# Hybrid layer on eight cores: 38 small matrix products added on TensorE in the state-space stage

## The chip, the cores and the metric

The kernel runs on one Trainium2 chip with 8 cores in one launch. The metric is device time in microseconds (us) of the slowest core. Each core has TensorE (PE, with its weight loads shown apart as PEld), VectorE (DVE), ScalarE (ACT), GpSimd (POOL) and SyncE (SP), which issues DMAs. The engines run their own queues in order and wait for each other through semaphores.

## The reference

Four residual blocks on x of 4 x 1024 x 128, float32; each gets the layer norm of x: attention with relu scores, a mixture of experts, a state-space block, and the same mixture of experts again. The change lies in the state-space block:

```python
xs = silu(conv(x @ in_w.T) + conv_b)             # 256 channels
delta = softplus(xs @ wd1.T @ wd2.T + wd2_b)
A = -exp(A_log)                                  # 256 x 16
Bm = xs @ wb.T; Cm = xs @ wc.T                   # 16 columns each
h = exp(d_l[:, :, None] * A) * h + (d_l * x_l)[:, :, None] * b_l[:, None, :]   # one step
y_l = einsum('ben,bn->be', h, c_l)
y = (y + xs * W_D) * silu(skip)
return resid + y @ out_w.T
```

## The kernel before

Two cores share a batch element of 1024 tokens. Each core puts out one half (512 tokens, "own"), and works through the other half only for the state that it hands over. Channels lie on the partitions in two tiles of 128 (index e, `MT = 2`); the 16 states are handled one at a time. `UNITS` lists 32 pairs (half, state): units 0 to 15 are the earlier half, of which only the end state (`carry`) is wanted, 16 to 31 are the own half.

A unit of the own half (i = 16 + n) runs like this, with the engines' queues written out by hand in `run`:

- ACT, `decay` (L1439): exp of delta times A, one for each e. The first decays go to PSUM (`psD`, three banks), later ones to SBUF in the place of `suffix` and `dx`.
- The feed, delta * x * B. For unit 16 DVE makes it (`feed_on_dve`, L1359) from dx and a row of B that PE spreads over the partitions (`own_spread`, `spread_row`, L1549); for unit 17 POOL does (L1229). For units 18 to 31 ACT multiplies the turned dx (tokens on partitions) with a column of B (`scale_feed`, L1448, four instructions each, two buffers), and PE turns it back into `psF[e]` (`turn_feed`, L1592).
- DVE, `scan` (L1510), one for each e, adds to the semaphore `walked`. The earlier half has `shrink` (L1496) instead.
- POOL multiplies the state with C (`multiply_out`, L1377); for the last unit DVE does (L1514). PE adds the products up over n into `psY[e]` with the identity (L1643). PE turns feeds `TURN_AHEAD = 3` states ahead of these sums. At n = `SKIP_AT` = 1 it also computes the skip branch (L1631).

What PE does between the two halves, in the order of its queue: the z product for delta (`raise_z`, L1188); `columns` (L1571), 16 products of only 16 columns of data that give the columns of B on the tokens, into `psX[0]`; a wait for `own_ready`, which ACT raises when it has copied these columns (L1470, put before decay 26 in ACT's order); xs times W_D into `psY[e]` (L1618, with start, so it overwrites the banks `psX[0]` and `psX[1]`); `own_spread(0)` (L1549) into `psB`; `turn_dx` (L1582), eight transposes behind waits for `delta_ready` and `dx_ready`, into `psF`. Then comes the loop over n, which begins with `turn_feed` of unit 18. ACT copies the turned dx (L1475) before decay 33 and scales the first feed after decay 35.

`delta_ready` counts DVE's `make_delta` (L1209, before unit 11), two for each half; `dx_ready` counts DVE's `feed_own` (L1236, before unit 14); `dve_feed` counts the six feeds that DVE makes, the sixth for unit 16.

A float32 product with 512 columns of data is two instructions in the trace, a float32 transpose one.

Of the kernel before, what the change touches and what calls it, by code (L numbers as in the profile page):

```python
# [15 lines left out]
P = 128  # L16
TB = S // P
HALF = S // 2
HALVES = S // HALF
# [10 lines left out]
MT = ME // P  # L30
# [975 lines left out]

SSM_RING, ROWS, PARTS_OUT, LAG = 4, 4, 3, 1
WARM_OWN = 0
BANKS = 3  # L1010
PAD = 4
SOFT_STEPS = MT + 2
# [4 lines left out]
OWN = OWN_AT[0]  # L1017
# [26 lines left out]
EARLY_SPREADS = [i for i in range(OWN) if FEED_BY[i] == "dve"]  # L1044
OWN_SPREADS = [n for n in range(MN) if FEED_BY[OWN + n] == "dve"]
# [9 lines left out]
class StateSpace:  # L1055
# [237 lines left out]
    def run(self):  # L1293

        nc, k, xs, xT, halves = self.nc, self.k, self.xs, self.xT, self.halves
        delta, dx, feed, suffix = self.delta, self.dx, self.feed, self.suffix
        with ExitStack() as ctx:
# [9 lines left out]
            psD, psX = [pb(f"psD{j}") for j in range(BANKS)], [pb(f"psX{j}") for j in range(5)]  # L1307
            psT, psC, psL, psZ = psX[0], psX[1:3], psX[1], psX[2:4]
            psY, psF, psB, psOut, psK = psX[0:2], psX[2:4], psX[4], psD[0:2], psD[1:3]
# [9 lines left out]
            decay_ready, dve_feed, pool_feed = sem("decay_ready"), sem("dve_feed"), self.pool_feed  # L1319
            walked, carried, pool_out, dve_out, summed = sem("walked"), sem("carried"), sem("pool_out"), sem("dve_out"), sem("summed")  # L1320
# [225 lines left out]
            def _(pe):  # L1546
# [11 lines left out]
                def early_spreads(stage):  # L1558
                    for q in range(len(EARLY_SPREADS)):
                        if SPREAD_AT[q] == stage:  # L1560
                            early_spread(q)

                def own_spread(q):
                    pe.wait_ge(dve_feed, FEED_PLACE[OWN_AT[OWN_SPREADS[q - 1]]] + 1 if q else len(EARLY_SPREADS))
                    spread_row(MR + OWN_SPREADS[q], own, psB)

                def columns():

                    for t in self.tiles[own]:
                        for e in range(MT):  # L1570
                            mm = pe.matmul(psX[0][:, (t - CT) * MN:(t - CT + 1) * MN], xs[:, e, t * P:(t + 1) * P], k.w_low[:, e, MR:MR + MN],  # L1571
                                           start=(e == 0), stop=(e == MT - 1))
                    mm.then_inc(own_turned, 1)

                def turn_dx():

                    pe.wait_ge(self.delta_ready, HALVES * MT)
                    pe.wait_ge(self.dx_ready, HALVES * MT)
                    for t in range(CT):
                        for e in range(MT):  # L1580
                            at = (t * MT + e) * P % HALF
                            mm = pe.transpose(psF[t * DX_PARTS // CT][:, at:at + P], dx[:, e, HALF + t * P:HALF + (t + 1) * P], k.ident[:, :])  # L1582
                        if t % (CT // DX_PARTS) == CT // DX_PARTS - 1:
                            mm.then_inc(own_turned, 1)
# [10 lines left out]
                pe.wait_ge(k.ssm_weights_loaded, k.ssm_weights_total)  # L1595
                pe.wait_ge(self.low_ready, 1)
                early_spreads("first")
                for _ in range(WARM_OWN):
                    pe.matmul(psX[1][:, :], k.ident_b[:, :], k.spread[:, 0:HALF // P], start=True, stop=True)
                early_spreads("turn")  # L1600
                self.turn(pe, own, psT)
                early_spreads("convolve")
# [9 lines left out]
                early_spreads("last")  # L1612

                columns()
                pe.wait_ge(k.w_d_ready, 1)
                pe.wait_ge(own_ready, COLUMNS)
                for e in range(MT):
                    pe.matmul(psY[e][:, :], k.w_d_diag[:, e], xs[:, e, halves[own]], start=True, stop=False)  # L1618
                own_spread(0)
                turn_dx()  # L1620
                q = 1
                for n in range(MN):
                    while q < len(OWN_SPREADS) and OWN_SPREADS[q] <= n + 2:
# [164 lines left out]
```

## Time and profile before

| | us |
|---|---|
| median of 3 runs | 337.93 (337.73 to 338.08) |
| the profiled execution, its own time | 338.3 |
| span of its slowest core (core 7) | 336.5 |
| spans of all cores | 334.0 to 336.5 |
| PE busy, core 7 | 298.0 (89%) |
| DVE busy | 236.1 (70%) |
| ACT busy | 215.5 (64%) |
| POOL busy | 148.0 (44%) |

The span is the time from the first to the last instruction of a core; 1.8 us lie around it. Of core 7's span, attention and the first expert stage take some 200 us, the state space proper about 200 to 296, and the second expert stage the rest. PEclk in the profile is the TensorE clock that the chip granted, as a share of 2.4 GHz: 1.00 is that, 0.50 is 1.2 GHz. In the rows below, a timeline row gives start, length, engine, line, operation, what is written and read, and the count of instructions merged; in brackets stands the idle time before it and what ended it. A row of the view by windows gives the stretch, its length, then busy us (and instructions) of PE, PEld, DVE, ACT and POOL, then the granted clock, the share of the DMA engines and GB/s.

### The profile page before, as it was taken

To read this page: it belongs to the slowest core of one execution; us is meant where nothing else is said; L and a number is where in the kernel's file an instruction comes from. 1 tells how busy PE (TensorE), PEld (TensorE's weight loads), DVE (VectorE), ACT (ScalarE), POOL (GpSimd) and SP (SyncE) were. 2 spreads that over 40 slices of the span, in tenths; PEclk is the share of its full clock that TensorE was granted. 3 is DMA by queue.
4 is the path that set the end of the run, shared out by engine and by line. 5 is a ranking of instruction groups with operands and counts; after the bars stand their busy time and mean duration, and the time that the engine had idled before them with its cause. 6 is when DMAs were issued, how large, how long until landed. Compare 5 with 4: busy or idle time off the path is not lost. (4 is left out here: it accounts for less than half of the span.)

```text
span 336.5 us, 5070 instructions; the slowest of 8 cores (334.0 to 336.5 us)
## 1 busy us (share of the span) xinstructions
PE 298.0 (89%) x1565; PEld 147.1 (44%) x1565; DVE 236.1 (70%) x492; ACT 215.5 (64%) x401; POOL 148.0 (44%) x122
## 2 busy tenths in 40 slices
PE   7999999999999997989889976984839999988995
PEld 3532222222324224657656542332335555456673
DVE  4587868768777782797563158967895999766564
ACT  1368677876888794534443282999797999502652
POOL 3100007992140000764384142997667998410661
PEclk9999999999999999999999995798567999999998
DMA  5033329440000000000000040264303353000001
GB/s 141 0 93 105 97 50 283 104 117 2 2 0 2 0 3 1 1 2 0 0 2 0 1 118 15 64 109 110 102 16 79 76 112 94 0 2 0 1 2 31
DMA packets 15772, 16.29 MB, mean 48 GB/s; under 512 B 4225, under 2 KB 9922, under 8 KB 15746
## 3 DMA queue, kind: packets, MB, share of 16 engines
q1 hardware_dynamic: 15026, 15.31, 17.9%
q10 hardware_dynamic: 720, 0.66, 0.8%
q8 instruction: 13, 0.21, 0.3%
q14 instruction: 13, 0.11, 0.1%
HBM read 11.90 MB, written 0.39 MB: 37 GB/s over the span
## 5 line engine op out<-in xcount | busy, mean ns | idle before, releaser
L289 ACT ACTIVATE att_w<-att_scores 128x512 f32<-128x512 f32 x151 | 80.0, 609 | 21.9 <-PE att_scores L455 21.6
L371 DVE TENSOR_SCALAR att_w<-att_scores 128x512 f32<-128x512 f32 x105 | 68.3, 687 | 21.7 <-PE att_scores L455 19.4
L823 POOL TENSOR_TENSOR ffn_hidden_low<-ffn_hidden,ffn_hidden_high 128x512 fp32r<-128x512 f32 (+1 forms) x30 | 37.3, 1251 | 83.9 <-ACT ffn_hidden_high L857 83.9
L467 PE MATMUL att_psO<-att_w,att_v_in 128*32 128x512 f32 x512 | 70.7, 604 | 3.3 <-issue 3.3
L1377 POOL TENSOR_TENSOR ssm_part<-ssm_state,ssm_c_all 128x1024 f32<-128x1024 f32 x15 | 35.4, 2363 | 9.7 <-DVE ssm_state L1510 7.3
L455 PEld LDWEIGHTS att_scores<-att_q,att_k 32*128 32x128 f32 x256 | 13.0, 181 | 53.7 <-issue 52.7
L894 DVE TENSOR_TENSOR ffn_silu<-ffn_silu,ffn_psC 128x512 f32<-128x512 f32 (+1 forms) x26 | 16.7, 644 | 25.3 <-PE ffn_psC L950 23.3
L455 PE MATMUL att_scores<-att_q,att_k 32*128 32x512 f32 x256 | 33.7, 495 | 0.8 <-ACT att_v_in L282 0.4
L849 ACT ACTIVATE ffn_silu<-ffn_psP 128x512 f32<-128x512 f32 (+1 forms) x32 | 18.2, 574 | 23.5 <-PE ffn_psP L692 23.4
L1643 PE MATMUL ssm_psX<-ssm_part,ident 128*128 128x512 f32 x60 | 31.7, 623 | 0.0
L1229 POOL TENSOR_TENSOR ssm_feed<-ssm_dx,ssm_b_all 128x1024 f32<-128x1024 f32 x12 | 28.1, 2365 | 3.9 <-DVE ssm_feed L1496 2.5
L857 ACT CAST ffn_hidden_high<-ffn_hidden 128x512 fp32r<-128x512 f32 (+1 forms) x32 | 18.9, 593 | 11.3 <-DVE ffn_hidden L899 10.3
L1448 ACT ACTIVATE ssm_scaled<-ssm_dx_turned,ssm_b_columns 128x256 f32<-128x256 f32 x56 | 23.8, 495 | 2.0 <-PE ssm_psX L1592 2.0
L1592 PEld LDWEIGHTS ssm_psX<-ident,ssm_scaled 128*128 128x128 f32 x112 | 14.9, 153 | 21.5 <-issue 11.1
L1592 PE MATMUL ssm_psX<-ident,ssm_scaled 128*128 128x128 f32 x112 | 18.7, 296 | 6.1 <-ACT ssm_scaled L1448 6.0
L899 DVE TENSOR_TENSOR ffn_hidden<-ffn_silu,ffn_psG 128x512 f32<-128x512 f32 (+1 forms) x32 | 20.8, 653 | 4.2 <-PE ffn_psG L692 3.4
L1496 DVE SCALAR_TENSOR_TENSOR ssm_feed<-ssm_psD,ssm_feed 128x512 f32<-128x512 f32 x32 | 20.3, 685 | 4.6 <-ACT ssm_psD L1439 4.6
L1439 ACT ACTIVATE ssm_psD<-ssm_suffix,neg_a 128x512 f32<-128x512 f32 x32 | 20.4, 680 | 4.9 <-PEq L744 3.1
L467 PEld LDWEIGHTS att_psO<-att_w,att_v_in 128*32 128x32 f32 x512 | 11.9, 108 | 21.1 <-issue 11.8
L252 POOL TENSOR_TENSOR xn<-xn,b_out 128x1024 f32<-128x1024 f32 x1 | 2.4, 2383 | 41.7 <-DMA part_rows<-in_part_rows 41.7
L1510 DVE TENSOR_TENSOR_SCAN ssm_state<-ssm_suffix,ssm_carry,ssm_psX 128x512 f32<-128x512 f32 x14 | 17.8, 1278 | 3.1 <-PE ssm_psX L1592 2.8
L1510 DVE TENSOR_TENSOR_SCAN ssm_state<-ssm_dx,ssm_carry,ssm_psX 128x512 f32<-128x512 f32 x14 | 17.9, 1279 | 2.3 <-PE ssm_psX L1592 1.8
(248 smaller groups left out, 524.5 us busy)
## 6 DMA issues: line engine op xcount, KB each, us to landing
ssm_c_all<-bc_rows SPq DMA_DIRECT2D x16, 256.0 KB, 4.2
ssm_b_all<-bc_rows SPq DMA_DIRECT2D x12, 256.0 KB, 4.9
att_k<-att_two_terms SPq DMA_DIRECT2D x28, 64.0 KB, 2.1
att_q<-att_two_terms SPq DMA_DIRECT2D x28, 64.0 KB, 2.1
w<-in_fc SPq DMA_DIRECT2D x1, 1024.0 KB, 8.7
x<-in_x SPq DMA_DIRECT2D x2, 256.0 KB, 5.1
w<-in_fc SPq DMA_DIRECT2D x1, 512.0 KB, 6.2
conv_w<-in_conv_w SPq DMA_DIRECT2D x1, 512.0 KB
```

Of the source, the lines that this page charges most:

```text
L289: act.activation(w[:, u % W_RING, j], scores[u % RING][:, halves[j]], ACT.Relu, scale=SCALE).then_inc(act_relu, 1)
L371: dve.tensor_scalar(w[:, u % W_RING, j], scores[u % RING][:, halves[j]], SCALE, 0.0, ALU.mult, ALU.max).then_inc(dve_relu, 1)
L455: pe.matmul(scores[u % RING][:, halves[j]], qk["k"][r, g, kt * P:(kt + 1) * P], qk["q"][r, g, halves[half]], start=True, stop=True).then_i ...
L467: mm = pe.matmul(psO[j * STRIP:(j + 1) * STRIP, :], v_in[:, kt, (g * HG + j) * VW:(g * HG + j) * VW + STRIP], w[:, (2 * m + j // 2) % W_RI ...
L823: eng.tensor_tensor(hidden_low[:, n % RING_H, cols], hidden[:, n % RING_H, cols], hidden_high[:, n % RING_H, cols].bitcast(F32), ALU.subtr ...
L899: dve.tensor_tensor(hidden[:, n % RING_H, cols], silu[:, s % 2, cols], psG[s % 2][:, cols], ALU.mult).then_inc(hidden_ready, 1)
L1229: pool.tensor_tensor(self.feed[:, i % SSM_RING], self.dx[:, :, cols], b, ALU.mult).then_inc(self.pool_feed, 1)
L1377: pool.tensor_tensor(part_place(n), state[:, OWN_AT[n] % SSM_RING], c, ALU.mult).then_inc(pool_out, 1)
L1448: ins = act.mul(scaled[:, place % 2, t], dx_turned[:, t], b_columns[:, t, n:n + 1])
L1510: dve.tensor_tensor_scan(state[:, i % SSM_RING, e], decay_place(i, e)[0], made, carry[:, n, e:e + 1], ALU.mult, ALU.add).then_inc(walked, 1)
L1592: mm = pe.transpose(psF[e][:, t * P:(t + 1) * P], scaled[:, place % 2, t, e * P:(e + 1) * P], k.ident[:, :])
L1643: mm = pe.matmul(psY[e][:, :], k.ident[:, :], part_place(n)[:, e], start=False, stop=(n == MN - 1))
```

## The change

At two places PE gets products whose result nobody reads. A helper `warm(bank, products)` issues `products` matrix products of the bf16 identity with 512 columns of a bf16 constant (`k.spread`) into a PSUM bank. Behind `columns` 12 go into `psX[1]`, then PE waits for the first of the two own deltas, then 8 more; then the old order goes on with the wait for ACT's copy. Behind `turn_dx` PE waits for DVE's sixth feed (which has read `psB`), 10 products go into `psB`, then PE waits for the first scan of the own half, then 8 more. An unused loop (its count `WARM_OWN` was 0) goes. Nothing else changes: the outputs and all other instructions are the same.

```diff
-WARM_OWN = 0
+
+WARM_COLUMNS, WARM_DELTA, WARM_TURNED, WARM_WALKED = 12, 8, 10, 8
@@ the queue of PE
+                def warm(bank, products):
+                    for _ in range(products):
+                        pe.matmul(bank[:, :], k.ident_b[:, :], k.spread[:, 0:HALF // P], start=True, stop=True)
+
@@
                 early_spreads("first")
-                for _ in range(WARM_OWN):
-                    pe.matmul(psX[1][:, :], k.ident_b[:, :], k.spread[:, 0:HALF // P], start=True, stop=True)
                 early_spreads("turn")
@@
                 columns()
+
+                warm(psX[1], WARM_COLUMNS)
+                pe.wait_ge(self.delta_ready, (HALVES - 1) * MT + 1)
+                warm(psX[1], WARM_DELTA)
                 pe.wait_ge(k.w_d_ready, 1)
                 pe.wait_ge(own_ready, COLUMNS)
                 for e in range(MT):
                     pe.matmul(psY[e][:, :], k.w_d_diag[:, e], xs[:, e, halves[own]], start=True, stop=False)
                 own_spread(0)
                 turn_dx()
+
+                pe.wait_ge(dve_feed, len(EARLY_SPREADS) + len(OWN_SPREADS))
+                warm(psB, WARM_TURNED)
+                pe.wait_ge(walked, OWN * MT + 1)
+                warm(psB, WARM_WALKED)
                 q = 1
```

## Rows read from the trace of the kernel before

**Rows 1.** The profile page: its first line and the granted clock in 40 slices.
```profile
span 336.5 us, 5070 instructions; the slowest of 8 cores (334.0 to 336.5 us)
...
PEclk9999999999999999999999995798567999999998
```

**Rows 2.** The view of cores: span and mean granted clock of core 6.
```profile
core 6: 335.4 us, clock 0.959
```

**Rows 3.** Timeline of PE, core 7 (start, length, line, count, idle before).
```profile
228.66 1.86 PE L1571 MATMUL ssm_psX<-w_low,ssm_xs 128*128 128x16 f32 x16
...
236.38 3.75 PE L1618 MATMUL ssm_psX<-ssm_xs,w_d_diag 128*128 128x512 f32 x4 [5.86 <-ACT ssm_b_columns L1470]
...
239.93 1.92 PE L1549 MATMUL ssm_psX<-low,ident 96*128 96x512 f32 x2
...
241.64 1.49 PE L1582 MATMUL ssm_psX<-ident,ssm_dx 128*128 128x128 f32 x8
...
248.27 1.97 PE L1592 MATMUL ssm_psX<-ident,ssm_scaled 128*128 128x128 f32 x8 [5.15 <-ACT ssm_scaled L1448]
...
257.96 0.60 PE L1592 MATMUL ssm_psX<-ident,ssm_scaled 128*128 128x128 f32 x4
...
258.40 1.02 PE L1643 MATMUL ssm_psX<-ssm_part,ident 128*128 128x512 f32 x2
...
259.26 0.60 PE L1592 MATMUL ssm_psX<-ident,ssm_scaled 128*128 128x128 f32 x4
```

**Rows 4.** Timeline of ACT, core 7.
```profile
242.72 1.08 ACT L1475 COPY ssm_dx_turned<-ssm_psX 128x512 f32<-128x512 f32 x2 [1.14 <-PE ssm_psX L1582]
...
246.52 1.70 ACT L1448 ACTIVATE ssm_scaled<-ssm_dx_turned,ssm_b_columns 128x256 f32<-128x256 f32 x4
...
249.35 1.70 ACT L1448 ACTIVATE ssm_scaled<-ssm_dx_turned,ssm_b_columns 128x256 f32<-128x256 f32 x4
...
259.90 1.72 ACT L1448 ACTIVATE ssm_scaled<-ssm_dx_turned,ssm_b_columns 128x256 f32<-128x256 f32 x4 [1.95 <-PE ssm_psX L1592]
```

**Rows 5.** Timeline of DVE, core 7.
```profile
233.42 1.28 DVE L1209 SCALAR_TENSOR_TENSOR ssm_delta<-ssm_psX,ssm_soft 128x512 f32<-128x512 f32 x2
...
238.28 1.29 DVE L1236 TENSOR_TENSOR ssm_dx<-ssm_delta,ssm_xs 128x512 f32<-128x512 f32 x2
...
241.98 1.22 DVE L1359 TENSOR_TENSOR ssm_feed<-ssm_dx,ssm_psX 128x1024 f32<-128x1024 f32 x1 [1.19 <-PE ssm_psX L1549]
...
244.51 4.81 DVE L1510 TENSOR_TENSOR_SCAN ssm_state<-ssm_psD,ssm_carry,ssm_feed 128x512 f32<-128x512 f32 x4
...
258.70 2.58 DVE L1510 TENSOR_TENSOR_SCAN ssm_state<-ssm_suffix,ssm_carry,ssm_psX 128x512 f32<-128x512 f32 x2 [2.53 <-PE ssm_psX L1592]
```

**Rows 6.** View by windows, core 7: busy time of engines, granted clock, DMA.
```profile
231.00:234.00 3.00, 0.00 (x0) 0.00 (x0) 1.20 (x4) 2.97 (x6) 2.24 (x2) 0.72 0.33 75
...
243.00:246.00 3.00, 0.12 (x2) 0.00 (x0) 2.91 (x7) 2.21 (x5) 0.00 (x0) 0.99 0.01 3
...
249.00:252.00 3.00, 2.13 (x10) 1.73 (x9) 2.77 (x3) 3.00 (x7) 2.75 (x2) 0.50 0.10 23
```

**Rows 7.** Timeline of DVE, core 6.
```profile
241.78 1.22 DVE L1359 TENSOR_TENSOR ssm_feed<-ssm_dx,ssm_psX 128x1024 f32<-128x1024 f32 x1 [0.42 <-PE ssm_psX L1549]
```

**Rows 8.** Timeline of ACT, core 6.
```profile
258.89 1.71 ACT L1448 ACTIVATE ssm_scaled<-ssm_dx_turned,ssm_b_columns 128x256 f32<-128x256 f32 x4 [1.20 <-PE ssm_psX L1592]
```

**Rows 9.** View by windows, core 6, the same columns.
```profile
239.00:242.00 3.00, 3.00 (x9) 1.44 (x9) 2.58 (x7) 1.99 (x4) 1.73 (x1) 0.71 0.50 167
...
243.50:246.00 2.50, 0.00 (x0) 0.00 (x0) 2.41 (x6) 1.61 (x3) 0.00 (x0) 1.00 0.00 0
```

**Rows 10.** Timeline of PE, core 7: the end of the stage and after.
```profile
288.95 4.46 PE L1643 MATMUL ssm_psX<-ssm_part,ident 128*128 128x512 f32 x10
...
298.37 4.04 PE L976 MATMUL ffn_psC<-spread,ident_b 128*128 128x512 bf16 x18 [1.20 <-PEq L1297]
```

**Rows 11.** The page's groups of instructions: POOL's products with C.
```profile
L1377 POOL TENSOR_TENSOR ssm_part<-ssm_state,ssm_c_all 128x1024 f32<-128x1024 f32 x15 | 35.4, 2363 | 9.7 <-DVE ssm_state L1510 7.3
```

## The prediction

> **What bounds the kernel now.** I read first the page, whose chain of work covers only the last 40 us (all in the second expert stage), so for the state space the waits have to be followed engine by engine. The granted clock in 40 slices is 9 (full speed) but for slices 25 to 30, about 202 to 255 us [rows 1]. The change lies at the end of that dip. The PE timeline shows why the dip has several parts: PE finishes the columns of B at 228.66 + 1.86 = 230.5 and idles 5.9 us until ACT has copied them (236.38); it works till 243.1 and idles again 5.15 us until ACT has scaled the first feed (248.27) [rows 3]. The windows show the clock at full speed before each idle stretch, falling inside 231 to 234 with PE at zero, back at 0.99 in 243 to 246 with PE idle, and at 0.50 again in 249 to 252, just when the products return [rows 6]. 0.50 is the lower level, 1.2 GHz; 1.00 is 2.4 GHz.
>
> Three engines meet in this stage. A unit of the own half costs DVE two scans, 4.81 / 2 = 2.4 to 2.6 us; ACT four multiplications and two decays, 249.35 - 246.52 = 2.83 us [rows 4, 5]; and PE at full clock two turns (0.44 each) and two products with the identity (0.86 each), 2.6 us [rows 3]. At half clock PE needs 5.2 and becomes the bound. That is visible as three waits on core 7: DVE waits 1.19 us for the spread of B (its feed at 241.98) and 2.53 us for turned feeds before 258.70 [rows 5]; ACT waits 1.14 us for the turned dx (242.72) and 1.95 us for the double buffer of scaled feeds, freed by PE (259.90) [rows 4]. With PE at full clock ACT is the slowest, at 2.83 a unit, so what ends the stage earlier is what moves ACT's row of 14 scaled feeds; DVE's 2.53 overlaps it and must not be added.
>
> **The change, part by part.** It adds 38 products, bf16, 128 columns of weights and 512 of data. The same product stands in the trace at L976: 18 start-to-end in 4.04 us, of which one takes 0.38, so (4.04 - 0.38) / 17 = 0.215 us each at full clock [rows 10], 0.43 at half.
>
> Behind the columns: 12 products run 230.5 to 233.1. Then a wait for the first delta, which DVE has made about 234.1 (two in 1.28 from 233.42 [rows 5]); 8 products, to 235.8. L1618 starts at 236.38 as before, for ACT's copy sets it, so the cost is nil while the clock is full (0.6 us to spare). At half clock the 8 would end at 234.1 + 3.4 = 237.5, 1.1 late. Behind the new wait on PE are queued only L1618, the own spread and the turn of dx, none of which can start before 236.38. No DMA and no queue of SP or POOL is touched.
>
> What it gives there: L1618 (four instructions) takes 4 x 0.43 instead of 3.75, to 238.1; the spread at L1549 0.86 instead of 1.7, to 239.0. The spread then no longer keeps DVE: its feed starts at 240.8 instead of 241.98 (gain 1.19). The turn of dx waits for dx (238.28 + 1.29 = 239.6) and ends about 240.5 instead of 243.1; ACT's copy at 242.72 can start at 241.6. Then both first scans (244.51) come 1.19 earlier, 243.3, and ACT's first scaled feed, which comes 2.01 behind the start of the scans because its ring slot waits for one, at 245.33 instead of 246.52.
>
> Behind the turn of dx: wait for DVE's feed, end 241.9; 10 products to 244.1; wait for the first scan (243.3 + 1.3 = 244.6); 8 products to 246.35. The first scaled feed is ready at 245.33 + 1.70 = 247.05, so the cost is again nil at full clock (0.7 to spare). At half clock throughout they would end 241.9 + 4.3 + 3.4 = 249.6 and delay the first turn by 2.6.
>
> What it gives there, if the clock stays full: PE's order from the second turn is turn, product, turn, product, four skip products (4 x 0.43), turn, product, turn. From 249.9 (second scaled feed 245.33 + 2.83 + 1.70) these take 4 x 0.44 + 3 x 0.86 + 1.72 = 6.1, to 256.0. ACT wants the fifth scaled feed at 245.33 + 4 x 2.83 = 256.65, where it now begins at 259.90. So its wait of 1.95 goes too, with 0.65 to spare. Gain of core 7: 1.19 + 1.95 = 3.14, say 3.2 (259.90 - 256.65 = 3.25). Next is ACT's own pace. POOL with 2.36 a unit is not the bound [rows 11]. The tail hangs on PE: ten products 4.46 us from 288.95, behind the last turn, which waits for ACT's last scaled feed [rows 10]; so the end moves with ACT, one to one.
>
> **Other cores.** The time is the slowest core's. Core 6 ends at 335.4 [rows 2], but it reached this stage late (L1618 about 0.6 us behind core 7) and lost less: 0.42 in DVE's feed [rows 7] and 1.20 at ACT [rows 8], 1.6 in all, because its clock was back before 242 (0.71 in 239 to 242) and held through 243.5 to 246 with PE idle [rows 9]. Core 7 would end at 336.5 - 3.2 = 333.3, core 6 at 335.4 - 1.6 = 333.8. Core 6 becomes the slowest: 336.5 - 333.8 = 2.7 is the gain of the kernel at full clock.
>
> **The remaining hole.** After the first turn (247.05 to 247.9) PE still idles 2.0 us, to 249.9, and the two holes around the products (0.6 and 0.7) lie just ahead; nothing in the change fills them. Whether the clock holds over that is the unknown of this forecast. From below: core 6 held it with PE idle all of 243.5 to 246 [rows 9], cost 0. From above: in 231 to 234 it fell within 3 us of idleness [rows 6], cost as follows. The nearest stretch at half clock with PE at work is core 6's: taken up about 237.0, and 0.71 as the mean of 239 to 242 puts the rise at 240.7 [rows 9], so 3.8 us. Half speed for 3.8 us costs 1.9 us of PE's work, less the 0.65 spare and a little idleness: 1.1 us at ACT. It needs to happen on one late core only, of eight whose falls lie at different places, so I take it as the likelier: slowest core 333.8 + 1.1 = 334.9, gain 1.6.
>
> Many products of the stretch from 240 to 250 are transposes. Core 6 held full clock from 240.7 past 246 with little but eight of them in it [rows 9]. The Trainium skill, "TensorE: Matmul & The Clock Gate", Part 4, says that the full clock "doesn't engage for transpose-mode", which does not count as busy in the same way; the trace of core 6 speaks rather against it. By that rule the clock could also fall at about 242, between dx and the first warm products, as a case of its own below.
>
> **The rivals, their prices and chances.** The profiled execution is 338.3 us with a span of 336.5; the median of the runs is 337.93. Gains are taken off the median.
> Forecast, 0.42: one more fall near 250 on a late core, gain 1.6: 336.3.
> A, 0.27: the clock holds everywhere, gain 2.7: 335.2.
> B, 0.13: it also falls about 242 (this is what the page's rule above would make of it). From the row, the products are then half-speed for 3.8 us, which is 1.9 late; 0.7 is to spare ahead of the first turn, and DVE has work until 248.1, so only about 0.6 of it reaches ACT or DVE, beside the later fall: 336.3 + 0.6 = 336.9.
> C, 0.10: the products do not keep the clock, they only fill time, and the falls come as now: 337.9. For it speaks that the change has two waits in which PE idles (1.0 and 1.4 us) and that the columns, 16-column products, are hardly work; against it that in 298 to 302 these same bf16 products run at full clock after 1.2 us of idleness (slices of 9 in [rows 1], 0.215 us each [rows 10]).
> D, 0.07: slower. The clock falls in front of each part and the products run at half speed. 8 of them delay L1618 by 1.1, which is then itself slow; the second lot delays the first turn by 2.6: 337.9 + 3.7 = 341.6 at worst, and 339.0 if only the first happens. It decides at one point: if the clock is at half when the 8 products behind delta begin (234.1), their end passes 236.38.
> 0.01 is left for the rest.
>
> **Numbers.** Predicted 336.3. The range 334.9 to 337.3 takes in the forecast, A and B, 0.82, with 0.3 of error in the schedule at the lower end. A run tells differences over about 0.2% (0.7 us) from none: faster 0.83 (forecast, A, B and a trace), same 0.10 (C), slower 0.07 (D).
>
> **What would show it.** PE's timeline: L1618 in about 1.9 us from an unchanged start; DVE's feed L1359 without a wait for L1549; ACT's L1475 without a wait and its first L1448 1.2 us earlier; the wait of 1.95 gone or under 1.1; the granted clock 1.00 in 231 to 249 on all cores; core 6's or another late core's fall near 250. The forecast is wrong if L1618 starts later than ACT's copy allows, if the first turn waits for products and not for ACT, or if the scans stay behind PE with the clock full.

## The result and the profile after

The changed kernel runs in 336.38 us (median of 4 runs, 336.26 to 336.51), the kernel before in 337.83 beside it. The ratio is 0.9958, with a 95% interval of 0.9941 to 0.9976: faster by 0.4%, 1.4 us. Forecast were 336.3 and a gain of 1.6. In all that follows a median takes in every execution, a ratio leaves out those in which the cores of a die show a lower granted clock and take some 4 to 10% longer.

The page of the changed kernel, its first line and the granted clock in 40 slices:

```profile
span 334.5 us, 5137 instructions; the slowest of 8 cores (332.1 to 334.5 us)
...
PEclk9999999999999999999999995799998999999999
```

Against [rows 1] the dip of slices 28 to 31 (counted from 1) is gone, but for an 8 in slice 31 (about 251 to 259 us). The view of cores (span, mean granted clock) shows two groups:

```profile
core 0: 332.2 us, clock 0.971
core 1: 334.1 us, clock 0.974
core 2: 334.5 us, clock 0.980
```

Cores 3, 4 and 6 are like core 0 (332.1 or 332.2), cores 5 and 7 like core 1 (334.1). PE's timeline on core 2, the slowest now, answers to [rows 3]:

```profile
228.88 1.86 PE L1572 MATMUL ssm_psX<-w_low,ssm_xs 128*128 128x16 f32 x16
230.80 2.54 PE L1578 MATMUL ssm_psX<-spread,ident_b 128*128 128x512 bf16 x11
234.37 1.90 PE L1578 MATMUL ssm_psX<-spread,ident_b 128*128 128x512 bf16 x8 [1.03 <-DVE ssm_delta L1210]
236.59 1.96 PE L1625 MATMUL ssm_psX<-ssm_xs,w_d_diag 128*128 128x512 f32 x4 [0.32 <-ACT ssm_b_columns L1471]
238.38 1.02 PE L1550 MATMUL ssm_psX<-low,ident 96*128 96x512 f32 x2
239.92 1.06 PE L1587 MATMUL ssm_psX<-ident,ssm_dx 128*128 128x128 f32 x8 [0.52 <-DVE ssm_dx L1237]
242.19 2.33 PE L1578 MATMUL ssm_psX<-spread,ident_b 128*128 128x512 bf16 x10 [1.20 <-DVE ssm_feed L1360]
244.78 1.90 PE L1578 MATMUL ssm_psX<-spread,ident_b 128*128 128x512 bf16 x7 [0.27 <-DVE ssm_state L1511]
247.19 1.09 PE L1597 MATMUL ssm_psX<-ident,ssm_scaled 128*128 128x128 f32 x8 [0.51 <-ACT ssm_scaled L1449]
250.02 1.12 PE L1597 MATMUL ssm_psX<-ident,ssm_scaled 128*128 128x128 f32 x4 [1.73 <-ACT ssm_scaled L1449]
```

The product with W_D (L1618 before, L1625 now) still waits for ACT's copy and takes 1.96 us instead of 3.75. The new products, L1578, end ahead of what follows them each time: the wait that ends last is ACT's, not theirs. (One product of 12 and one of 8 have no record here.) The last row shows the hole of 1.73 us that the change leaves. The windows of core 2 (columns as in [rows 6]) show what the clock made of it:

```profile
231.00:234.00 3.00, 2.33 (x11) 0.87 (x9) 1.22 (x5) 2.97 (x5) 2.28 (x2) 1.00 0.51 114
243.00:246.00 3.00, 2.73 (x14) 1.09 (x12) 2.91 (x5) 2.31 (x5) 0.02 (x1) 1.00 0.00 0
249.00:252.00 3.00, 1.98 (x6) 1.47 (x7) 2.36 (x3) 3.00 (x8) 3.00 (x2) 0.67 0.52 87
```

1.00 where [rows 6] had 0.72; at 243 to 246 it is 1.00 with PE at work; then, just behind the hole, a fall to 1.2 GHz. DVE's feed on core 2 has no wait before it, where [rows 5] had 1.19:

```profile
240.91 1.22 DVE L1360 TENSOR_TENSOR ssm_feed<-ssm_dx,ssm_psX 128x1024 f32<-128x1024 f32 x1
```

ACT's timeline on core 2, first and fifth scaled feed, answers to [rows 4]:

```profile
241.72 1.06 ACT L1476 COPY ssm_dx_turned<-ssm_psX 128x512 f32<-128x512 f32 x2
...
245.45 1.69 ACT L1449 ACTIVATE ssm_scaled<-ssm_dx_turned,ssm_b_columns 128x256 f32<-128x256 f32 x4
...
257.97 1.71 ACT L1449 ACTIVATE ssm_scaled<-ssm_dx_turned,ssm_b_columns 128x256 f32<-128x256 f32 x4 [1.14 <-PE ssm_psX L1597]
```

The copy of the turned dx waits for nobody any more, and the wait at the fifth feed is 1.14 instead of 1.95 [rows 4]. On core 0 the fifth comes without a wait:

```profile
244.49 1.69 ACT L1449 ACTIVATE ssm_scaled<-ssm_dx_turned,ssm_b_columns 128x256 f32<-128x256 f32 x4
...
255.78 1.69 ACT L1449 ACTIVATE ssm_scaled<-ssm_dx_turned,ssm_b_columns 128x256 f32<-128x256 f32 x4
```

So three lengths describe a core, and I use them for all runs: the start of L1618; from there to ACT's first scaled feed; and from the first to the fifth, 11.29 us where ACT never waits.

| | start of L1618 | to the first feed | first to fifth | span |
|---|---|---|---|---|
| before, core 7 | 236.38 | 10.14 | 13.38 | 336.5 |
| before, core 6 | 236.95 | 9.37 | 12.57 | 335.4 |
| after, core 2 | 236.59 | 8.86 | 12.52 | 334.5 |
| after, core 0 | 235.63 | 8.86 | 11.29 | 332.2 |

Everything behind the fifth feed is the same within 0.1 to 0.3 us. Core 2 gained 1.3 + 0.9 against core 7 of before; the cores that lag by 2 us do so for two reasons of about equal size, a start that is later by 0.7 to 1.1 and a fall of the clock worth 1.1 to 1.2. The later start is not made in this stage: from DVE's first statistics of the block (205.6 to 206.7) to L1618 it is 29.85 to 29.90 us on all eight cores, and 29.84 to 29.94 before the change.

### The profile page after: what moved, and what is told of

Same layout as the page of the kernel before. It is cut to its first block and busy times, and to the rows that moved or that the text cites. A ratio compares the mean times of both kernels' runs of the same rounds, so it can differ in the third digit from the quotient of the medians.

```text
span 334.5 us, 5137 instructions; the slowest of 8 cores (332.1 to 334.5 us)
## 1 busy us (share of the span) xinstructions
PE 300.8 (90%) x1594; PEld 147.4 (44%) x1603; DVE 235.9 (71%) x492; ACT 214.9 (64%) x401; POOL 148.1 (44%) x122
## 5 line engine op out<-in xcount | busy, mean ns | idle before, releaser
L1655 PE MATMUL ssm_psX<-ssm_part,ident 128*128 128x512 f32 x60 | 30.9, 609 | 0.0
L857 ACT CAST ffn_hidden_high<-ffn_hidden 128x512 fp32r<-128x512 f32 (+1 forms) x32 | 18.8, 592 | 11.3 <-DVE ffn_hidden L899 10.3
L1597 PEld LDWEIGHTS ssm_psX<-ident,ssm_scaled 128*128 128x128 f32 x112 | 14.2, 147 | 17.6 <-issue 10.9
L692 PE MATMUL ffn_psP<-ffn_xnT_high,w_high 128*128 128x512 f32 x30 | 15.5, 516 | 4.9 <-DVE ffn_hidden L899 2.8
L1597 PE MATMUL ssm_psX<-ident,ssm_scaled 128*128 128x128 f32 x112 | 17.8, 285 | 2.3 <-ACT ssm_scaled L1449 2.2
```

Source lines behind the costliest of these rows:

```text
L692: mm = pe.matmul(out, w[i], x[j], start=(n == 0), stop=(n == 2))
L1597: mm = pe.transpose(psF[e][:, t * P:(t + 1) * P], scaled[:, place % 2, t, e * P:(e + 1) * P], k.ident[:, :])
L1655: mm = pe.matmul(psY[e][:, :], k.ident[:, :], part_place(n)[:, e], start=False, stop=(n == MN - 1))
```

## The experiments

All were timed in five rounds beside the kernel before; ratios are to it.

**Only the first half** (the products behind the columns).

```diff
-WARM_COLUMNS, WARM_DELTA, WARM_TURNED, WARM_WALKED = 12, 8, 10, 8
+WARM_COLUMNS, WARM_DELTA, WARM_TURNED, WARM_WALKED = 12, 8, 0, 0
```

> Only the 12 and 8 products behind the columns; none behind the turn of dx (its two waits stay). Theory (clock): the spread is no longer late, so ACT's first scaled feed keeps its 1.2 us gain; the clock then falls between 242 and 247 while PE idles 6.5 us, PE starts the turns at half speed and ACT loses about 1.2 us at the fifth scaled feed instead of about 1.0: 336.6, almost all of the change's gain. Rival (each part carries half): 337.1, with an ACT wait of 1.9 us left as on the slowest core before.

Measured: 336.93, ratio 0.9972 (0.9959 to 0.9986). To the first feed it is 8.86 us on all cores, as in the full change: that gain is the first half's. From first to fifth it varies from 12.20 to 13.80. Core 1 is the worst, by its windows and by ACT's first and fifth feed:

```profile
241.00:244.00 3.00, 0.00 (x0) 0.00 (x0) 2.91 (x7) 2.26 (x5) 0.43 (x1) 0.58 0.00 0
249.00:252.00 3.00, 2.83 (x8) 1.70 (x9) 2.36 (x2) 3.00 (x8) 2.69 (x2) 0.50 0.36 124
252.00:255.00 3.00, 3.00 (x7) 1.65 (x7) 1.28 (x1) 3.00 (x7) 0.80 (x2) 0.50 0.31 99
```

```profile
244.60 1.69 ACT L1449 ACTIVATE ssm_scaled<-ssm_dx_turned,ssm_b_columns 128x256 f32<-128x256 f32 x4
...
258.40 1.71 ACT L1449 ACTIVATE ssm_scaled<-ssm_dx_turned,ssm_b_columns 128x256 f32<-128x256 f32 x4 [2.41 <-PE ssm_psX L1597]
```

The clock fell with PE idle, and PE did its turns, sums and skip branch up to there at 1.2 GHz. I had expected an ACT wait of about 1.2 everywhere; on this core it is 2.41, since it stays at half clock to 255, and 0.81 to 1.31 on the others. 336.93 lies between the two expectations (336.6 and 337.1) and decides for neither.

**Only the second half.**

```diff
-WARM_COLUMNS, WARM_DELTA, WARM_TURNED, WARM_WALKED = 12, 8, 10, 8
+WARM_COLUMNS, WARM_DELTA, WARM_TURNED, WARM_WALKED = 0, 0, 10, 8
```

> Only the 10 and 8 products behind the turn of dx; none behind the columns. Theory: the fall at 231 to 234 stays, L1618 takes 3.75 us and DVE waits up to 1.2 us for the spread as before; the products hold the clock at 2.4 GHz from about 242 to 249, so ACT's wait at the fifth scaled feed goes from 1.95 to 1.0 or less: 336.9. Rival (the second part saves nothing because the clock falls again at 250 in any case): 337.8.

Measured: 337.16, ratio 0.9980 (0.9962 to 0.9999). The interval only just leaves out 1. Here it is the other way round. To the first feed cores 1, 2, 4 and 7 need 10.14 as before, since the spread is late, the others 8.94 to 9.35; from first to fifth those four need 11.3, with no fall behind the hole, and the others 12.4 to 12.6. So most cores lost at one of the two places alone; the slowest, core 6, lost at both (9.35 and 12.55). Windows of core 1, then of core 6:

```profile
231.00:234.00 3.00, 0.00 (x0) 0.00 (x0) 1.84 (x5) 2.96 (x5) 2.26 (x2) 0.55 0.55 184
249.00:252.00 3.00, 1.56 (x8) 1.04 (x9) 2.82 (x3) 3.00 (x8) 3.00 (x2) 1.00 0.24 42
```

```profile
231.00:234.00 3.00, 0.00 (x0) 0.00 (x0) 1.22 (x5) 2.97 (x5) 2.27 (x2) 0.94 0.35 129
249.00:252.00 3.00, 1.37 (x5) 1.22 (x6) 2.39 (x3) 3.00 (x7) 3.00 (x2) 0.78 0.34 60
```

The halves alone save 1.0 and 0.8 us by their medians (337.92 beside both); together they save 1.4 to 1.5. The sum, 1.8, is off that by less than the runs can tell, so whether the halves simply add up stays open.

**The same products, narrow.** All 38 products and all waits, 16 columns of data each.

```diff
-                        pe.matmul(bank[:, :], k.ident_b[:, :], k.spread[:, 0:HALF // P], start=True, stop=True)
+                        pe.matmul(bank[:, 0:16], k.ident_b[:, :], k.spread[:, 0, 0:16], start=True, stop=True)
```

> All 38 products and all waits of the change, each product with 16 columns of data instead of 512. Theory (the gain comes only from the clock, and columns of data keep it): falls at 231 to 234 and 244 to 247 as before the change, 337.8. Rival (the waits or instructions in PE's queue bring the gain, or the mere issue of products keeps the clock): 336.4.

Measured: 337.87, ratio 0.9997 (0.9982 to 1.0012): nothing. PE's timeline on core 4:

```profile
231.33 0.45 PE L1578 MATMUL ssm_psX<-spread,ident_b 128*128 128x16 bf16 x12
235.12 0.38 PE L1578 MATMUL ssm_psX<-spread,ident_b 128*128 128x16 bf16 x8 [3.34 <-DVE ssm_delta L1210]
237.34 3.75 PE L1625 MATMUL ssm_psX<-ssm_xs,w_d_diag 128*128 128x512 f32 x4 [1.84 <-ACT ssm_b_columns L1471]
```

As many instructions, the same waits, and L1625 takes 3.75 us again. So the waits and the instructions in the queue bring nothing, and the gain comes through the clock. The issue of 16-column products did not hold it; 512 columns of data did, with as many products.

**The hole filled.** The change and seven more products behind the first turn.

```diff
-WARM_COLUMNS, WARM_DELTA, WARM_TURNED, WARM_WALKED = 12, 8, 10, 8
+WARM_COLUMNS, WARM_DELTA, WARM_TURNED, WARM_WALKED, WARM_FED = 12, 8, 10, 8, 7
@@
                         for e in range(MT):
                             turn_feed(ACT_FEEDS[0], e)
+                        warm(psB, WARM_FED)
```

> The change and 7 more products (1.5 us) behind the first turn of a scaled feed, where PE idles 1.7 us before the second. Theory: the last fall (249.5 on the cores that end late) goes, ACT's wait of 1.0 to 1.1 at the fifth scaled feed goes with it, slowest core 333.1 instead of 334.1 to 334.5: 335.3. Rival (the 2 us between late and early cores come from the start of the stage alone, the fall costs nothing): 336.4.

Measured: 335.46, ratio 0.9927 (0.9906 to 0.9949), a gain of 2.5 us; only the two kernels below that fill the hole too come as low. Its interval still touches the change's (0.9941 to 0.9976), so the 0.9 us between the medians are uncertain in size; what the hole cost is seen in the lengths: from first to fifth it is 11.28 to 11.32 on all eight cores, where four needed 12.38 to 12.52. The clock falls at 241 here too, on cores 1, 2 and 7, and nowhere near 250. PE on core 5, its slowest:

```profile
247.50 1.09 PE L1597 MATMUL ssm_psX<-ident,ssm_scaled 128*128 128x128 f32 x8 [0.51 <-ACT ssm_scaled L1449]
248.43 1.67 PE L1578 MATMUL ssm_psX<-spread,ident_b 128*128 128x512 bf16 x7
250.33 0.66 PE L1597 MATMUL ssm_psX<-ident,ssm_scaled 128*128 128x128 f32 x4 [0.22 <-ACT ssm_scaled L1449]
```

The four-instruction turn at 250.33 takes 0.66 where it took 1.12. The span is 333.5 us, and the cores still differ (332.1 to 333.5) by when they start L1618, 235.37 to 236.90.

**Products too late at the turn.** Twice as many behind the turn of dx.

```diff
-WARM_COLUMNS, WARM_DELTA, WARM_TURNED, WARM_WALKED = 12, 8, 10, 8
+WARM_COLUMNS, WARM_DELTA, WARM_TURNED, WARM_WALKED = 12, 8, 20, 16
```

> The change with 20 and 16 products behind the turn of dx instead of 10 and 8: they end near 249.8 instead of 246.3, so the first turn of a scaled feed starts 2.6 to 2.8 us after ACT has it ready, with the clock at 2.4 GHz. Theory: PE's two products and turns catch up, only what is left over at the fifth scaled feed reaches ACT, about 1 us, and the late fall near 250 is gone in exchange: 336.4, like the change. Rival (the delay goes through one to one, as the prediction priced it for products that are late): 338 or more.

Measured: 338.01, ratio 0.9991 (0.9974 to 1.0008). The gain is all gone. My theory missed; the rival, one to one, was nearer to the time but not to the mechanism. PE on core 2, with the clock at 2.4 GHz throughout, and ACT's first and fifth feed:

```profile
242.85 7.94 PE L1578 MATMUL ssm_psX<-spread,ident_b 128*128 128x512 bf16 x35 [1.20 <-DVE ssm_feed L1360]
250.63 1.04 PE L1597 MATMUL ssm_psX<-ident,ssm_scaled 128*128 128x128 f32 x8
252.76 0.63 PE L1597 MATMUL ssm_psX<-ident,ssm_scaled 128*128 128x128 f32 x4 [1.10 <-DVE ssm_state L1511]
```

```profile
246.11 1.69 ACT L1449 ACTIVATE ssm_scaled<-ssm_dx_turned,ssm_b_columns 128x256 f32<-128x256 f32 x4
...
259.04 1.71 ACT L1449 ACTIVATE ssm_scaled<-ssm_dx_turned,ssm_b_columns 128x256 f32<-128x256 f32 x4 [1.38 <-PE ssm_psX L1597]
```

The turn is late by 250.63 - (246.11 + 1.69) = 2.83 us, and first to fifth takes 12.93 instead of 11.29 on the six cores whose clock held: 1.64 are lost, 1.19 were to spare. On cores 6 and 7 the clock fell at 241 to 242 as well, and there it takes 14.61. On core 6 the turn starts at 250.97, 4.51 behind its feed (244.77 + 1.69), and 3.32 are lost: 1.19 to spare again. So beyond 1.19 us the delay goes through one to one: products that have no time left hand a fall of the clock on.

The row at 252.76 shows what my expectation left out. I had PE catch up with the second turn at once; but the second turn writes where DVE reads the first, so PE waits 1.10 us for DVE's scan. That scan starts at 251.33, 0.70 behind the start of the late turn; on core 6 it is 0.71, and there the view names PE's turn as what DVE waited 4.11 us for (on core 2 it names a decay of ACT that ends at 251.2). The second turn comes 2.14 behind its feed (248.93 + 1.69), and 0.5 of that is to spare at the fifth feed.

This explains 1.64 against 11.29, but only 0.4 against a late core of the change, which needs 12.5. The rest of what the time lost is at other cores: in the profiled execution the slowest, core 1, starts L1618 at 238.15, 1.6 later than core 2 of the change, for a reason ahead of this stage; and in seven of the twelve executions the slowest core shows a mean clock of 0.971 or 0.972, that of cores 6 and 7 here, which end at 335.9 and 335.6 from early starts.

**Products too late at the columns.**

```diff
-WARM_COLUMNS, WARM_DELTA, WARM_TURNED, WARM_WALKED = 12, 8, 10, 8
+WARM_COLUMNS, WARM_DELTA, WARM_TURNED, WARM_WALKED = 12, 16, 10, 8
```

> The change with 16 products behind the first delta instead of 8: they end near 237.5, so L1618 starts 1.1 us later than ACT's copy allows. Theory: the spread then ends at 240.1 and DVE wants it at 240.8, the turn of dx waits for 0.5 us less; cost near 0, and the clock falls at other places at most: 336.3. Rival (1.1 us late is 1.1 us lost, as the prediction priced it): 337.4.

Measured: 336.88, ratio 0.9969 (0.9947 to 0.9991). That lies midway between the two expectations (336.3 and 337.4), and the interval overlaps the change's, so the time alone decides nothing. The profile says more, PE and ACT's first feed on core 1:

```profile
234.71 3.63 PE L1578 MATMUL ssm_psX<-spread,ident_b 128*128 128x512 bf16 x16 [1.04 <-DVE ssm_delta L1210]
238.17 1.88 PE L1625 MATMUL ssm_psX<-ssm_xs,w_d_diag 128*128 128x512 f32 x4
```

```profile
245.79 1.69 ACT L1449 ACTIVATE ssm_scaled<-ssm_dx_turned,ssm_b_columns 128x256 f32<-128x256 f32 x4
```

L1625 starts late, and the first feed comes 7.62 us behind it instead of 8.86: the 1.24 us of delay vanish whole before they reach ACT. From DVE's first statistics to the first feed it is 38.77 us here and 38.71 on core 2 of the change. The slowest core of this execution (335.0) is one that started the block 0.4 later than core 2 of the change. Here L1625 ran at full clock (1.88 us); what the same delay costs when it runs at half was not tried.

**The dip before the stage.** The hole filled, and products in PE's gaps at the end of the first expert stage.

```diff
+                        if first_done and c == chunks - 1 and s >= NE - 2:
+                            warm_tail(2)
                         pe.wait_ge(*low_signal(c, s, more))
@@
+                def warm_tail(products, bank=psP[0]):
+                    for _ in range(products):
+                        pe.matmul(bank[:, :], k.ident_b[:, :], k.spread[:, 0:HALF // P], start=True, stop=True)
+
                 def turn_out(c):
+                    if first_done and c == chunks - 1:
+                        warm_tail(4, psC)
@@
                         mm.then_inc(o_turned, 1)
+                    if first_done and c == chunks - 1:
+                        warm_tail(9, psC)
```

> The kernel with the hole filled, and about 23 more products of the same kind in the gaps of PE at the end of the first expert stage and behind its last transposes. Theory (the clock at half from 201 to 214 costs what DVE waits for spreads there, 0.5 + 0.5 us): the granted clock stays 1.00 through 198 to 216, DVE's first feeds come 0.5 to 1.0 earlier and the whole state space with them: 334.7. Rival (another engine, ACT or POOL, sets the pace from 210 on): 335.4, no change against the hole-filled kernel.

Measured: 335.58, ratio 0.9923 (0.9897 to 0.9949), no difference from the kernel with the hole filled. The windows of core 3, of this kernel and of the hole-filled one:

```profile
204.00:210.00 6.00, 4.35 (x15) 1.66 (x13) 5.61 (x18) 1.30 (x2) 1.62 (x1) 1.00 0.01 1
210.00:216.00 6.00, 4.70 (x11) 1.89 (x10) 5.55 (x13) 5.43 (x11) 5.92 (x5) 0.72 0.17 46
```

```profile
204.00:210.00 6.00, 3.52 (x8) 1.43 (x6) 5.06 (x18) 1.30 (x2) 1.30 (x1) 0.50 0.08 30
```

The clock now stays at 2.4 GHz to some point between 210 and 214, by the core, and DVE's first two feeds lose their waits of 0.54 and 0.48 us for spreads. But from DVE's first statistics of the block to L1618 it takes 29.4 to 29.9 us instead of 29.9: of 1.0 us at most 0.5 arrives, which the times don't tell from nothing. ACT takes the rest back, as the rival had it: on core 6 DVE gains 1.04 us of waits for spreads and gets 0.38 and 0.23 us more of waits for ACT's decays, which leaves 0.43, and 29.85 became 29.41; on core 1 the first of these waits is 0.84, and next to nothing is left.

**The hole filled with transposes.**

```diff
-                        warm(psB, WARM_FED)
+                        for _ in range(2 * WARM_FED):
+                            pe.transpose(psB[:, 0:P], k.ident[:, :], k.ident[:, :])
```

> As the kernel with the hole filled, but with 14 float32 transposes of 128 columns (two passes, 0.108 us each at 2.4 GHz, 1.5 us together) in place of the 7 bf16 products behind the first turn of a scaled feed. 
Measured: 335.56, ratio 0.9937 (0.9924 to 0.9950). First to fifth is 11.28 to 11.33 on all cores, as with products. PE on core 1, and its windows:

```profile
248.40 1.69 PE L1648 MATMUL ssm_psX<-ident 128*128 128x128 f32 x14
250.30 0.66 PE L1597 MATMUL ssm_psX<-ident,ssm_scaled 128*128 128x128 f32 x4 [0.21 <-ACT ssm_scaled L1449]
```

```profile
250.00:252.00 2.00, 1.79 (x11) 1.18 (x11) 1.79 (x2) 2.00 (x5) 2.00 (x2) 1.00 0.76 108
```

The clock is held just as well, so float32 transposes hold it here, in a hole between other turns. The Trainium skill, "TensorE: Matmul & The Clock Gate", Part 4, says that the full clock "doesn't engage" for transposes. That does not fit these: none of the eight cores fell near 250, and the measurement decides.

## Why the prediction was right, and where it was not

The mechanism, the path and the term that decides the time came out as forecast; the price of an early fall, one of the signs and the prices of lateness did not.

- **Bound and path.** ACT's row of scaled feeds sets the end, through PE only where the clock is at half. Right: to the first feed 8.86 instead of 10.14, a gain of 1.28 on core 7's terms against 1.19 forecast; 1.95 of wait gone on cores whose clock holds. DVE's wait of 2.53 us in front of a scan [rows 5] is still 1.76 on core 0 with the clock full, without a cost: it was right not to add it.
- **Gain at full clock.** Core 7 was put at 3.2; its lengths say (10.14 - 8.86) + (13.38 - 11.29) = 3.4. For the kernel I had 2.7 with the clock held everywhere, 335.2. The kernel with the hole filled gives 2.5, 335.46. The spare at the fifth feed was put at 0.65; it is 0.46 (PE's turn ends at 256.59, ACT starts at 257.05, core 5 with the hole filled).
- **The remaining hole.** Forecast was a fall near 250 on a late core for 1.1 us. It fell at 249.5 to 250.0 on the four late cores, and first to fifth is longer by 1.1 to 1.2; filling the hole takes that away and 0.9 us off the time. This step decides between 336.3 and 335.2, and it is shown by the run. That a late core would be hit was a chance in the forecast (0.42 against 0.27), not derived, and why a core falls at one place and not at another stays open. The time fits to 0.1 in part because both terms are smaller than forecast, 2.5 for 2.7 and 0.9 for 1.1.
- **The fall at about 242.** The sign "the granted clock 1.00 in 231 to 249 on all cores" failed: cores 0, 3, 4 and 6 fell at 241, between dx and the products (rival B). I had priced it at 0.6; it cost nothing, 11.29 from first to fifth and 8.86 before it. The term that failed is what is left over after the time to spare: I let the first turn be 1.2 late (1.9 less 0.7); it was 0.63 late on core 0 (246.81, its feed ready at 244.49 + 1.69), and by the kernel with late products 1.19 would have been free. Nor is B's cause shown: the four late cores ran the same eight transposes of dx and held, and 14 transposes held the clock in the hole. The windows of core 0:

```profile
239.00:242.00 3.00, 1.81 (x10) 1.06 (x11) 3.00 (x8) 2.42 (x5) 2.32 (x1) 0.89 0.07 10
242.00:245.00 3.00, 3.00 (x9) 1.16 (x8) 2.91 (x5) 2.31 (x5) 0.00 (x0) 0.55 0.00 0
249.00:252.00 3.00, 2.94 (x13) 1.84 (x14) 3.00 (x3) 3.00 (x8) 2.67 (x2) 1.00 0.46 116
```

  The products at half clock took the whole of 242 to 245 and PE was back at 2.4 GHz before the hole, which then did not bring a second fall. I had added this fall to the later one; in the changed kernel no core had both.
- **Rival C** (products only fill time) and its opposite are told apart by the narrow products: time filled with 16-column products is worth nothing.
- **Rival D**, slower, priced 1.1 for lateness at L1618 and 2.6 at the first turn, one to one. With the clock full, neither holds: 1.24 late at the columns costs ACT 0, as the spread has 1.5 us to spare ahead of DVE (239.4 to 240.91 on core 2), and at the turn the first 1.19 us are free. D's own case, lateness with L1618 and the spread at half clock, occurred in no run, so its 1.1 is not refuted; its 2.6 would be about 1.4 by the run at full clock.
- **Which core is slowest.** I took core 6 by its late start. Which cores are late differs from execution to execution, but that the slowest is one with a late start and the late fall was right in the profiled execution.
- **A reading.** The dip of [rows 1] is put at slices 25 to 30; slice 31 is a 7 and belongs to it, as core 7 is back at full clock only at about 256 (0.90 in 256 to 257). No sum rests on it.

## What to carry to other kernels

Filler work that keeps TensorE at its full clock is worth what the next real products would lose at half, and only where those products stand on the path; find the engine that waits for them first and count its wait. Look at all the gaps that follow each other, not at the longest one: here two filled gaps left a third of 1.7 us, and seven more products there gave 0.9 us on top of 1.4. Filling products must end before the wait that ends last anyway: 1.19 us of lateness were free here and all beyond went through, and doubling the second lot ate the whole gain. Products of 16 columns did nothing. And when one engine's wait is shortened, look for who waits next: at 210 us ACT took back half or all of it.

## What was not expected of the hardware

Cores of one launch lose the clock at different places of the same program: on the four that start early at 241, on the four that start late at 249.5 to 250.0, with the same instructions. The fall came on both groups behind stretches in which PE was neither idle nor full (1.81 of 3 us in 239 to 242 on core 0), and none of the single gaps there is longer than 1.8 us, while core 6 of before held through 2.5 us of idleness [rows 9] and fell only in 247 to 248 (0.78). So a gap can't be judged by its own length. And 14 float32 transposes held the clock in the hole as seven bf16 products did.
